# Gate and up projections as Strassen products over pairs of chunks, in a layer of attention and SwiGLU on 8 cores

### What does this kernel compute?

```python
x = L0_attn_x                                   # [4, 2048, 4096] f32
xn = layernorm(x)
s = attention(xn, Wq, Wk, Wv) @ Wo              # causal, 32 heads on 8 kv heads, rope
g = jnp.einsum('th,ih->ti', xn, w_gate) * s_gate    # i: 11008, int weights in -127..127
u = jnp.einsum('th,ih->ti', xn, w_up) * s_up
h = silu(g) * u
ffn = jnp.einsum('ti,hi->th', h, w_down) * s_down
x = x + s * silu(ffn)
```

### What was edited?

The inner dimension (32 blocks of x) is cut into halves c, the rows into halves n, and two chunks of one matrix (gate chunks 2p and 2p+1, then the same of up) are taken together as a 2x2 block matrix of weights. Step k is one such pair. In place of eight block products it does seven, of sums of blocks. The sums of x are made once by VectorE; the sums of weights (five for each k) before each product. ScalarE copies three products out of PSUM, VectorE combines them into the four result blocks; products 6 and 7 accumulate in PSUM on top of 1 and 4. The buffers of the sums take the room where h lay: 84 of its 86 blocks now go to HBM, and the down projection reads them back in 11 pieces, for four output columns each as they come. The weights have three slots, one of them in R2. `lay_down` no longer reorders the blocks.

```diff
+NM = IC
+def products():
+    for k in range(NM):
+        yield k, 2
+        if k:
+            yield k - 1, 7
+        for m in (5, 1, 3, 6, 4):
+            yield k, m
+    yield NM - 1, 7
+M_DONE = {km: n + 1 for n, km in enumerate(products())}
+STARTS = {2: 0, 5: 1, 1: 2, 3: 3, 4: 4}
+SUM_NO = {2: 1, 5: 2, 1: 3, 6: 4, 7: 5}
+def m_bank(k, m):
+    return (5 * k + STARTS[{6: 1, 7: 4}.get(m, m)]) % 8
...
+PIECES = [range(0, 8), range(8, 14), range(14, 20), range(20, 28), range(28, 36), range(36, 44),
+          range(44, 52), range(52, 60), range(60, 68), range(68, 76), range(76, 86)]
...
 def down_order():
-    for part in (range(EARLY), range(EARLY, EARLY + LATE)):
+    for e in range(len(PIECES)):
         for hc in range(4):
-            for e in part:
-                yield hc, e
+            yield hc, e
...
+        xnv = xn_own.rearrange("p (c b n t) -> p c b n t", c=2, n=2, t=512)
+        B = [[xnv[:, c, :, n, :] for n in range(2)] for c in range(2)]
+        XS = {1: R3[:, 0:8192].rearrange("p (b t) -> p b t", t=512),
+             6: R3[:, 8192:16384].rearrange("p (b t) -> p b t", t=512),
+             7: R2[:, 0:8192].rearrange("p (b t) -> p b t", t=512),
+             3: B[0][1], 4: B[1][0], 2: B[0][0], 5: B[1][1]}
...
+        wraw = [(WB[:, 12288:16384], WB[:, 4096:8192]), (WB[:, 8192:12288], WB[:, 0:4096]),
+                (R2[:, 12288:16384], R2[:, 8192:12288])]
...
+        def w_sum(k, m):
+            if m == 3:
+                return w_block(k, 0, 0)
+            if m == 4:
+                return w_block(k, 1, 1)
+            if m == 6:
+                return w_block(k, 1, 0)
+            if m == 7:
+                return w_block(k, 0, 1)
+            if k == 0 and m == 2:
+                return R3[:, 16384:18432]
+            at = 16384 + ((k % 2) * 3 + {2: 0, 5: 1, 1: 2}[m]) * 2048
+            return R2[:, at:at + 2048]
...
+            for k in range(2, NM):
+                if k >= 3:
+                    eng.wait_ge(S["pe_m"], M_DONE[k - 3, 7])
+                w = wuL if k % 2 else wgL
+                eng.dma_start(wraw[k % 3][1], w[k // 2 * 2 + 1, :, :]).then_inc(wss[k % 3], 16)
+                eng.dma_start(wraw[k % 3][0], w[k // 2 * 2, :, :]).then_inc(wfs[k % 3], 16)
...
+            for p in range(NM // 2 - 1):
+                eng.wait_ge(S["dv_h"], 2 * p + 1)
+                eng.dma_start(h_hbm[2 * p + 1, :, :], hbuf[1]).then_inc(h_out[1], 16)
+                eng.wait_ge(S["dv_h"], 2 * p + 2)
+                eng.dma_start(h_hbm[2 * p, :, :], hbuf[0]).then_inc(h_out[0], 16)
+            free = {0: (NM - 3, 7), 1: (NM - 2, 1), 2: (NM - 1, 1), 3: (NM - 1, 1), 4: (NM - 1, 3), 5: (NM - 1, 3),
+                    6: (NM - 1, 6), 7: (NM - 1, 4), 8: (NM - 1, 4), 9: (NM - 1, 7), 10: (NM - 1, 7)}
+            for e, blocks in enumerate(PIECES):
+                eng.wait_ge(S["pe_m"], M_DONE[free[e]])
+                last = min(blocks[-1], 83)
+                eng.wait_ge(h_out[0], 16 * (last // 2 + 1))
+                eng.wait_ge(h_out[1], 16 * ((last + 1) // 2))
+                if e == 10:
+                    eng.wait_ge(S["dv_h"], NM)
+                for i in blocks:
+                    if i < 84:
+                        eng.dma_start(h_place(i), h_hbm[i, :, :]).then_inc(h_in[e], 16)
...
+            for k, m in products():
+                eng.wait_ge(S["dv_s"], 5 * k + SUM_NO.get(m, 3))
+                if k == 0 and m in (1, 3, 4, 6, 7):
+                    eng.wait_ge(S["dv_t"], {1: 1, 6: 2, 3: 3, 7: 4, 4: 5}[m])
+                n = 5 * k + STARTS.get(m, 0) - 8
+                if m == 6:
+                    eng.wait_ge(S["ac_e"], 3 * k + 3)
+                elif m == 7:
+                    eng.wait_ge(S["dv_c"], 6 * k + 5)
+                elif n < 0:
+                    eng.wait_ge(S["ac_oev"], DC)
+                elif n % 5 < 2:
+                    eng.wait_ge(S["ac_e"], 3 * (n // 5) + n % 5 + 1)
                 else:
-                    eng.wait_ge(S["ac_g"], i - 1)
-                for d in range(DC):
-                    for half in range(2):
-                        mm = eng.matmul(bank(b * 2 + half), wgb[b][:, d * 128:(d + 1) * 128],
-                                        xn_own[:, d * 1024 + half * 512:d * 1024 + (half + 1) * 512],
-                                        start=(d == 0), stop=(d == DC - 1))
-                mm.then_inc(S["pe_g"], 1)
-                eng.wait_ge(wus[b], 16 * (i // 2 + 1))
-                if i >= 2:
-                    eng.wait_ge(S["dv_h"], i - 1)
-                for d in range(DC):
-                    for half in range(2):
-                        mm = eng.matmul(bank(4 + b * 2 + half), wub[b][:, d * 128:(d + 1) * 128],
-                                        xn_own[:, d * 1024 + half * 512:d * 1024 + (half + 1) * 512],
-                                        start=(d == 0), stop=(d == DC - 1))
-                mm.then_inc(S["pe_u"], 1)
+                    eng.wait_ge(S["dv_c"], 6 * (n // 5) + {2: 4, 3: 2, 4: 6}[n % 5])
+                for d in range(16):
+                    mm = eng.matmul(bank(m_bank(k, m)), w_sum(k, m)[:, d * 128:(d + 1) * 128], XS[m][:, d, :],
+                                    start=(d == 0 and m not in (6, 7)), stop=(d == 15),
+                                    skip_group_check=m in (6, 7))
+                mm.then_inc(S["pe_m"], 1)
...
+            def take(k, m):
+                eng.wait_ge(S["pe_m"], M_DONE[k, m])
+                if k:
+                    eng.wait_ge(S["dv_c"], 6 * (k - 1) + {2: 5, 5: 3, 1: 3}[m])
+                eng.activation(eM[m], bank(m_bank(k, m)), AF.Copy).then_inc(S["ac_e"], 1)
+            def silu(p, r):
+                eng.wait_ge(S["dv_c"], 6 * 2 * p + 6 - r)
+                if p:
+                    eng.wait_ge(h_out[r], 16 * p)
+                elif r == 0:
                     eng.wait_ge(s_out[0], 16 * 16)
                     eng.wait_ge(s_out[1], 16 * 16)
-                elif i >= 78:
-                    eng.wait_ge(h_out[i - 78], 64)
-                eng.activation(h_made(i), PS[:, b * 1024:(b + 1) * 1024], AF.Silu,
-                               scale=sgT_t[:, i:i + 1]).then_inc(S["ac_g"], 1)
+                i = 2 * p + r
+                eng.activation(hbuf[r], c2 if r else c1, AF.Silu, scale=sgT_t[:, i:i + 1]).then_inc(S["ac_g"], 1)
+            for k in range(NM):
+                if k % 2:
+                    silu(k // 2, 1)
+                take(k, 2)
+                if k % 2:
+                    silu(k // 2, 0)
+                take(k, 5)
+                take(k, 1)
...
+            def w_add(k, m):
+                sem = S["dv_s"]
+                if m == 2:
+                    eng.wait_ge(wss[k % 3], 16 * (k // 3 + 1))
+                    if k >= 2:
+                        eng.wait_ge(S["pe_m"], M_DONE[k - 2, 1])
+                if m == 5:
+                    eng.wait_ge(wfs[k % 3], 16 * (k // 3 + 1))
+                if m in (6, 7):
+                    eng.wait_ge(sem, 5 * k + 3)
+                if m == 2:
+                    eng.tensor_add(w_sum(k, 2), w_block(k, 1, 0), w_block(k, 1, 1)).then_inc(sem, 1)
+                elif m == 5:
+                    eng.tensor_add(w_sum(k, 5), w_block(k, 0, 0), w_block(k, 0, 1)).then_inc(sem, 1)
+                elif m == 1:
+                    eng.tensor_add(w_sum(k, 1), w_block(k, 0, 0), w_block(k, 1, 1)).then_inc(sem, 1)
+                elif m == 6:
+                    eng.tensor_sub(w_sum(k, 6), w_block(k, 1, 0), w_block(k, 0, 0)).then_inc(sem, 1)
+                else:
+                    eng.tensor_sub(w_sum(k, 7), w_block(k, 0, 1), w_block(k, 1, 1)).then_inc(sem, 1)
+            def last_blocks(k):
+                sem, at = S["dv_c"], 6 * k
+                p = k // 2
+                eng.wait_ge(S["pe_m"], M_DONE[k, 4])
+                eng.tensor_add(c21, bank(m_bank(k, 4)), eM[2]).then_inc(sem, 1)
+                if k % 2:
+                    eng.wait_ge(sem, at + 5)
+                    eng.wait_ge(S["ac_g"], 2 * p + 1)
+                    eng.scalar_tensor_tensor(hbuf[1], c2, suT_t[:, 2 * p + 1:2 * p + 2], hbuf[1],
+                                             ALU.mult, ALU.mult).then_inc(S["dv_h"], 1)
+                eng.wait_ge(S["pe_m"], M_DONE[k, 7])
+                eng.tensor_add(c11, bank(m_bank(k, 7)), c11).then_inc(sem, 1)
+                if k % 2:
+                    eng.wait_ge(sem, at + 6)
+                    eng.wait_ge(S["ac_g"], 2 * p + 2)
+                    eng.scalar_tensor_tensor(hbuf[0], c1, suT_t[:, 2 * p:2 * p + 1], hbuf[0],
+                                             ALU.mult, ALU.mult).then_inc(S["dv_h"], 1)
+            def first_blocks(k):
+                sem, at = S["dv_c"], 6 * k
+                eng.wait_ge(S["pe_m"], M_DONE[k, 3])
+                if k % 2:
+                    eng.wait_ge(S["ac_g"], k)
+                elif k:
+                    eng.wait_ge(S["dv_h"], k)
```

(128 more changed lines are left out.)

5 lines of the change are left out of this document (removed), and 3 rows, old and new, of the table SEM_NAMES.

### Where does the old version spend its time?

How to read it: one execution, slowest core, us unless ns; L and a number is a source line. 1 busy time by engine, 2 the same in 40 slices (tenths; PEclk the granted TensorE clock), 3 DMA queues, 4 the chain that set the end, 5 groups by cost and what they waited for, 6 DMA issues and landing times.

```text
span 5408.9 us, 58448 instructions; the slowest of 8 cores (5406.4 to 5408.9 us)
## 1 busy us (share of the span) xinstructions
PE 5292.6 (98%) x25096; PEld 2468.4 (46%) x25600; DVE 869.9 (16%) x1142; ACT 623.5 (12%) x792; POOL 319.4 (6%) x608
## 2 busy tenths in 40 slices
PE   5899999999999999999999999999999999999999
PEld 3444455455444444444444444444444444444444
DVE  6412455555100000000000000000000000000000
ACT  3200344444100000000000000000000000000000
POOL 1000000000000000000000000000000111111111
PEclk9999999999999999999999999999999999999999
DMA  8533332222345544444444444444444676666665
GB/s 143 82 58 55 60 59 52 47 56 47 63 94 95 101 88 85 84 86 88 87 78 75 77 78 74 78 75 78 78 77 73 143 132 114 108 115 109 112 115 88
DMA packets 167324, 460.71 MB, mean 85 GB/s; under 512 B 63520, under 2 KB 63648, under 8 KB 134816
## 3 DMA queue, kind: packets, MB, share of 16 engines
q0 software_dynamic: 86976, 371.23, 42.9%
q1 hardware_dynamic: 80096, 85.71, 5.1%
HBM read 786.14 MB, written 41.94 MB: 153 GB/s over the span
## 4 chain that ended last, share of the span: by engine, by line
PE 96%; DVE 1%; DMA 1%; issue 1%; ACT 0%; POOL 0%; DVEq 0%; ACTq 0%; POOLq 0%
PE PS L526 22%; PE PS L546 22%; PE PS L517 22%; PE PS L503 8%; PE PS L432 8%; PE PS L414 7%; PE PS L472 2%; PE PS L450 2%; PE PS L470 2%; DMA R<-x_seq 1%; DVE stats L637 1%; ACT R L565 0%; PE PS L397 0%; DVE R L647 0%; DVE R L714 0%
## 5 line engine op out<-in xcount | busy, mean ns | idle before, releaser
L526 PE MATMUL PS<-R,WB 128*128 128x512 bf16 x5395 | 1195.7, 379 | 5.7
L517 PE MATMUL PS<-R,WB 128*128 128x512 bf16 x5393 | 1195.6, 379 | 5.8
L546 PE MATMUL PS<-R,WB 128*128 128x512 bf16 x5394 | 1182.3, 379 | 5.8
L517 PEld LDWEIGHTS PS<-R,WB 128*128 128x128 bf16 x5504 | 538.5, 98 | 649.5
L546 PEld LDWEIGHTS PS<-R,WB 128*128 128x128 bf16 x5504 | 538.6, 98 | 649.4
L526 PEld LDWEIGHTS PS<-R,WB 128*128 128x128 bf16 x5504 | 538.6, 98 | 649.3
L738 DVE SCALAR_TENSOR_TENSOR R<-PS,suT_t,R 128x1024 bf16<-128x1024 f32 x86 | 110.4, 1284 | 2712.3 <-PE PS L526 2712.3
L432 PE MATMUL PS<-R,WB 128*128 128x512 bf16 x1914 | 478.5, 379 | 3.7
L414 PE MATMUL PS<-R,WB 128*128 128x512 bf16 x2000 | 445.4, 381 | 8.9 <-ACT R L565 6.6
L503 PE MATMUL PS<-R,WB 128*128 128x512 bf16 x2007 | 442.9, 381 | 8.1 <-DVE R L716 5.9
L596 ACT ACTIVATE R<-PS 128x1024 bf16<-128x1024 f32 (+3 forms) x384 | 311.6, 812 | 441.9 <-PE PS L450 441.9
(11 more groups left out here) (55 smaller groups left out, 1329.1 us busy)
## 6 DMA issues: line engine op xcount, KB each, us to landing
WB<-wuL POOLq DMA_DIRECT2D x86, 1024.0 KB, 10.2
WB<-wgL POOLq DMA_DIRECT2D x86, 1024.0 KB, 9.8
WB<-wdL POOLq DMA_DIRECT2D x192, 288.0 KB, 3.9
WB<-woL POOLq DMA_DIRECT2D x32, 1024.0 KB, 10.3
WB<-wdL POOLq DMA_DIRECT2D x128, 256.0 KB, 4.9
WB<-wqL POOLq DMA_DIRECT2D x31, 1024.0 KB, 9.0
R<-x_seq POOLq DMA_DIRECT2D x32, 512.0 KB, 10.1
WB<-x_ownT SPq DMA_DIRECT2D x32, 512.0 KB, 5.2
```

Of the source, the lines that this page charges most:

```text
L517: mm = eng.matmul(bank(b * 2 + half), wgb[b][:, d * 128:(d + 1) * 128], xn_own[:, d * 1024 + half * 512:d * 1024 + (half + 1) * 512], star ...
L526: mm = eng.matmul(bank(4 + b * 2 + half), wub[b][:, d * 128:(d + 1) * 128], xn_own[:, d * 1024 + half * 512:d * 1024 + (half + 1) * 512], ...
L546: mm = eng.matmul(bank(DOWN_BANK[hc % 4] + half), wdb[n % WD_SLOTS][:, k * 128:(k + 1) * 128], h_read(i)[:, half * 512:(half + 1) * 512], ...
```

### How long did it take before?

| | |
|---|---|
| time, median of 2 runs (lowest, highest) | 5526.0 us (5412.5, 5639.5) |
| the profiled execution's own time | 5410.4 us |
| its span | 5408.9 us |
| TensorE busy (PE) | 5292.6 us, 98% |
| VectorE (DVE), ScalarE (ACT), GpSimd (POOL) busy | 16%, 12%, 6% |
| share of the chain that ended last: gate line L517, up line L526, down line L546 | 22% each |
| granted clock of the cores, of full speed | 0.996 to 0.999 |
| DMA, mean over the span | 85 GB/s |

### Did it help?

The kernel now needs 5.4% less time.

The change made the kernel faster. The ratio of the times, after to before, is 0.9456 with a 95% interval of 0.9441 to 0.9471; the profiled execution took 5117.4 us where the one before took 5410.4 us. The five executions that the ratio counts lay between 5116.7 and 5118.8 us, against 5411.4 to 5412.5 us before. Over all 11 executions the median is 5298.1 us (before: 5614.9 us over 10), since in 6 of the 11 and 6 of the 10 the cores of one die or of both were granted a lower clock, and such executions are left out of the ratio and of every comparison here.

The account below looks back on a forecast made before the run. TensorE was taken to bound gate and up: 5410 - 297 us for removed matmuls + 5 + 15 us of waits = 5133 us, with jitter 5138 us. Range: 5105 to 5215 us, 8 times in 10.

Parts of the forecast that it names:

- starting time: Whole kernel: the sum starts from 5410 us, the profiled execution before the change.
- What bounds the stage, and what was removed: Gate and up: TensorE sets the time at 0.2159 us a matmul; 1376 of 11008 matmuls go, 297 us.
- Pace in groups of 16: Gate and up: groups of 16 matmuls with their own waits keep the down stage's pace, 0.2158 us a matmul.
- VectorE's added work stays hidden: Each pair in gate and up: VectorE's 11.7 us fit within 24.2 us of TensorE, with no steady wait.
- The strongest rival: Gate and up: a ring of waits exposes five weight sums per pair, 533 us, ending near 5650 us; slower by over 2%: 0.03.
- The allowances: Additions after removing 297 us: 5 us and 15 us of waits give 5133 us; jitter brings it to 5138 us.
- 5 us for the start: Start of gate and up: last sums of x take two times about 4.5 us while TensorE has products; a few us.
- 15 us for h coming back: Start of down projection: 33.3 MB take 134 us against 149 us of matmuls; tight, so 15 us of waits.
- 5 us for jitter: Product borders in gate and up: some jitter brings the sum from 5133 to 5138 us.

### Why the prediction had the mechanism right and its starting time wrong

**What bounds the stage, and what was removed: right.** The prediction took TensorE for the bound, at 0.2159 us a matmul, and 1376 of 11008 matmuls in gate and up as removed: 297 us. The stage from the first gate matmul to the first of the down projection shrank from 2375.9 to 2080.0 us, 295.9 us. This is the main cause of the outcome, and it is shown by a run: with one product of each pair computed twice, so that TensorE had its 11008 matmuls again and all else of the change stayed, the kernel took 5416.1 us against 5410.4 us before the change, a ratio of 1.0003 (0.9962 to 1.0044). That the change would make the kernel faster by over 2% was forecast at 0.94, and the ratio after to before is 0.9456.

**Pace in groups of 16: right.** It was read from the down stage, 0.2158 us; measured in the products 0.2158 us. Three waits ahead of each group cost nothing where what they wait for has already come.

**VectorE's added work stays hidden: right.** Forecast 11.7 us of 24.2 for each pair; the trace has VectorE busy 45% of the stage, 10.9 us. The strongest rival, waits that close into a ring between the three engines, is real as a mechanism and has room left here. With one more addition before each weight sum (VectorE busy 68%) the steady part lost nothing. With two more (82% of the longer stage, 22.6 us of work a pair) TensorE waited in all 86 pairs and the kernel took 5400.4 us, the gain gone. So the margin is between 5 and 10 additions of 1.22 us a pair, and it ends before VectorE has 24.2 us of work. The prediction priced the rival as the five weight sums laid bare, 6.2 us a pair. What the runs showed is another price: each pair loses only what the ring has over 24.2 us, 2.4 us of waits with ten additions, and about a third as much again, most of it matmuls at a lower clock.

**The allowances: too high.** The prediction added 5 us for the start, 15 us for h coming back, and 5 us for jitter, 25 us in all, to reach 5138 us. Measured were two waits, 1.3 us at the start and 0.9 us at the last pair, and the sum without allowances, 5410 - 297 = 5113 us, lies 4 us under the 5117 us measured. Most of those 4 us are that gate began 2.9 us later than before on the core profiled, and the wait at the last pair. The term that was mis-sized is the 15 us for h, where no wait was measured. It compared 134 us of transfer with 149 us of matmuls and called that tight. But the first pieces are called before gate and up end, and behind the first piece TensorE did not wait again. With every piece called only after the last product the kernel took 22 to 27 us more, 17.0 us of it one wait for the first piece, and none later. The 5 us at the start were forecast for the sums of x; they take 4.4 us each and come in time, but the margin there is the thinnest: it is where one more addition made TensorE wait, 3.8 us, though 1.0 us of VectorE's lateness came there from a wait of that run's own.

**The starting time: the step that failed.** The prediction added its terms to 5410 us, the profiled execution, and put at nothing what lies between that and the median execution, though the table of the kernel before had 5412.5 and 5639.5 us, a median of 5526 us. The median over the 11 executions after is 5298.1 us, above the range of 5105 to 5215 us; the profiled one took 5117.4 us, inside it. The 181 us between the two are not the work of the change: in the median execution four cores took 5277 to 5297 us at a granted clock of 0.958 to 0.966, while the other four took 5112 to 5116 us at 0.995 to 0.999, and the kernel before has such a gap too, 5614.9 us as the median of 10 executions against 5410.4 us. Started from the table's median, the same sum would have given 5526 - 297 + 25 = 5254 us, still 44 us short. The range named no condition for the clock. What lowers it in some executions was not tried and stays open.

### What carries over to other kernels?

Where TensorE sets a stage at its full pace, fewer matmuls are worth their count times the measured spacing, and the forecast is as good as the proof that the added work fits. That proof is not the busy share of the engine that got the work. Walk the ring of waits once around (product, copy out, combination, sums, product), add up what lies on it, and compare it with TensorE's period; here about 22.6 us of VectorE's work against a period of 24.2 us was already too much, since 3.6 us of product 7 lie in the ring beside it. And where single executions of a kernel lie 4% apart, as 5412.5 and 5639.5 us do, say which of them a forecast is for, or make its range hold both. For data that comes back from HBM ask two questions apart: is the rate enough, and is the first piece there in time.

### What did the runs show of the hardware?

A wait of TensorE can cost more than its length. After 2.7 us without a matmul the granted clock stood at 0.53 for 3.6 us, though TensorE had been at 1.00 before and at once had work again. In the kernel with two more additions before each weight sum such stretches made about 53 of the 77 us that came on top of 206 us of waits. Not every wait did it: on the slowest core 33 of the 42 waits of 2.7 us and more were followed by weight loads 0.43 us apart, and none of the 40 waits of 1.9 us, nor any wait of that length on the other cores. That activity releases a throttle is what the Trainium skill says in "TensorE: Matmul & The Clock Gate", section "What's actually happening", and this trace agrees as to the drop.

Not expected was a second, milder stretch, 14.5 us after the end of that wait and without another wait between. The weight loads, in the same execution:

```profile
2545.50 0.11 PEld L586 LDWEIGHTS PS<-R,WB 128*128 128x128 bf16 x1 [0.15 <-issue]
2545.76 0.11 PEld L586 LDWEIGHTS PS<-R,WB 128*128 128x128 bf16 x1 [0.15 <-issue]
2546.02 0.11 PEld L586 LDWEIGHTS PS<-R,WB 128*128 128x128 bf16 x1 [0.15 <-issue]
```

They start evenly 0.26 us apart, against 0.216 us at full clock and 0.43 us in the slow stretch, and the granted clock of that window is 0.81, between the two levels of 1.2 and 2.4 GHz; the kernel whose pieces of h come late shows the same some 10 us after its wait of 17.0 us (0.81 from 3946.5 to 3950 us). It shows without a long wait too: with one product of each pair computed twice, 54 weight loads of the down projection started 0.26 us apart, and no wait from the first product on had been over 1.3 us. The same page of the Trainium skill tells, in its section "Seeing it yourself", of a peak-current limiter that takes a die to 13/16 of the clock, 0.81, when three of its cores run dense matmuls. The value of 0.81 agrees. That it is held while the load lasts does not hold in the profiled executions here: in that of the kernel after, all eight cores ran dense matmuls for some 3270 us from gate on, each at the same full pace, with a granted clock of 1.00 in the windows of the slowest and 0.996 to 0.999 over the span; and the stretch at 0.81 in the kernel with two more additions lasted 3.6 us. The measurement decides. Its share of the 77 us is about 9 us. What brings it about was not tried.
